# Early load of the last row's x and g, its tokens normalised again on POOL, and new orders for the last three groups

## The diff under test

x and g of the last row get tensors of their own, x_last and g_last, laid over the memory of Wv's parts, and are loaded once the last value projection is done. A new POOL step xl makes the last row's xn from x_last, in place of DVE's step xn; tp reads x_last and g_last. The tails of all five lists are rewritten: among other things tg2 goes ahead of ch0, ts2 ahead of cl0 and to2 ahead of ts0; out7- (the last step of the row before) goes behind tp3, and its store ST- to the end of the transfers ahead of the td steps.

```diff
--- before.py
+++ after.py
@@ TENSOR_TAIL (rewritten whole; its end) @@
-S0.1 P2.2- O3- P1.0- T2.1 P1.1- O2- P0.0- T2.0 T2.2 T1.0 O1- P3.0 P3.1 P3.2 O0- P3.3 P2.0 P2.1 T1.1 P2.2 T0.0 O3
-P1.0 P1.1 O2 P0.0 O1 O0
+P1.0- S1.1 P1.1- O2- T2.0 P0.0- T2.2 T2.1 O1- P3.0 P3.1 P3.2 T1.0 P3.3 T1.1 P2.0 P2.1 P2.2 O0- T0.0 O3 P1.0 P1.1
+O2 P0.0 O1 O0
@@ SCALAR_TAIL (rewritten whole; its end) @@
-ch2- ch1- e0.2 e0.0 ph3.0 ph3.1 ph3.2 ch0- e0.3 ph3.3 ph2.0 ph2.1 e0.1 ph2.2 ph1.0 ch3 ph1.1 ph0.0 ch2 tg3 ch1
-ch0 tg2 tg1 tg0
+e1.1 ch1- e0.1 ph3.0 ph3.1 ph3.2 ch0- ph3.3 ph2.0 e0.0 ph2.1 e0.3 ph2.2 ch3 ph1.0 ph1.1 ch2 ph0.0 tg3 ch1 tg2
+ch0 tg1 tg0
@@ VECTOR_TAIL (rewritten whole; its end) @@
-tt3 m2.1 cl0-- m2.3 m1.1 c3- m0.3 m1.0 m0.2 cl3- m0.1 c2- ri3 ri2 ri1 m0.0 cl2- xn cl1- pw3.0 pw3.1 pw3.2 cl0-
-pw3.3 pd2.0 ri0 pd2.1 c3 pd2.2 pd1.0 cl3 c2 pd1.1 pd0.0 cl2 ts3 cl1 cl0 ts2 ts1 ts0 to1 to3 to0 to2
+m0.0 m0.1 c3- m1.2 ri3 cl3- m2.0 m1.0 m0.2 m2.1 c2- m2.2 cl2- m1.1 ri2 m0.3 cl1- ri1 pw3.0 pw3.1 pw3.2 cl0-
+pw3.3 pd2.0 pd2.1 ri0 pd2.2 c3 c2 cl3 pd1.1 pd1.0 pd0.0 cl2 ts3 cl1 ts2 cl0 ts1 to2 ts0 to1 to3 to0
@@ POOL_TAIL @@
-pl2.2--- pl1.0--- pl0.0--- pl1.1--- res- no1-- root- pl3.0-- pl3.1-- pl3.2-- pl3.3-- no0-- pl2.0-- pl2.1--
-pl2.2-- pl1.0-- pl1.1-- pl0.0-- out0- out1- out2- out3- no0- no1- out4- out5- pl3.0- out6- out7- pl3.1- pl3.2-
-pl3.3- pl2.0- pl2.1- pl2.2- pl1.0- pl1.1- pl0.0- no1 tp2 tp1 no0 tp0 tp3 tr3 tr1 tr0 tr2
+pl2.2--- pl1.1--- pl1.0--- pl0.0--- res- no1-- no0-- pl3.0-- pl3.1-- pl3.2-- pl3.3-- xl pl2.0-- pl2.1-- pl2.2--
+pl1.0-- pl1.1-- pl0.0-- root- out0- no1- out1- tp2 pl3.1- no0- pl3.0- out2- pl3.2- pl3.3- pl2.0- pl2.1- pl2.2-
+out3- pl1.0- pl1.1- out4- pl0.0- out5- out6- no1 tp3 out7- no0 tp0 tp1 tr2 tr1 tr3 tr0
@@ TRANSFER_TAIL @@
-W3-- IW3-- R3-- W2-- IW2-- W1-- R2-- IR3-- W0-- R1-- R0-- W3- IR2-- IW3- R3- IW2- W2- IR2- W0- W1- IR3- R2- R0-
-R1- W3 LX R3 IW3 ST- IR3 IW2 IR2 td1 td3 td0 td2
+W3-- R3-- W2-- IW2-- W1-- IW3-- R2-- IR3-- W0-- R1-- IR2-- R0-- W3- IW3- R3- W2- W1- IR3- R2- R1- IW2- W0- W3
+IR2- R0- R3 IW3 IW2 IR2 IR3 ST- td2 td1 td3 td0
@@ row-end lists @@
-BY_TILE_AT_END = "gelu ya st nm res root out ST".split()
+BY_TILE_AT_END = "gelu ya xn st nm res root out ST".split()
-AT_END = "ty tg ts tr to tp td".split()
+AT_END = "ty tg ts tr to tp td xl ta".split()
@@ -308,6 +308,10 @@
     late.close()
     wq_s = pair("wq", [P, DC, H * E])
     wk_s = pair("wk", [P, DC, KV * E])
+    after_values = ExitStack()
+    x_last = sb("x_last", [P, T, D], F32, after_values)
+    g_last = sb("g_last", [P, T, D], F32, after_values)
+    after_values.close()
     wv_s = pair("wv", [P, DC, KV * E])
     wo_s = pair("wo", [P, H, D])
     xnT = pair("xnT", [P, DC, B * L])
@@ -452,6 +456,7 @@
     y_done, y_taken = sem("y_done"), sem("y_taken")
     last_split = sem("last_split")
     bias_there = sem("bias_there")
+    last_x_in, last_g_in = sem("last_x_in"), sem("last_g_in")
     x_b_in, g_b_in, xn_b_made, gelu_done, res_made = (
         sem("x_b_in"), sem("g_b_in"), sem("xn_b_made"), sem("gelu_done"), sem("res_made"))
     stats3_done, aggr3_done, var3_made, rstd3_made, z_made, out_made, out_stored, pool_chain = (
@@ -620,6 +625,11 @@
                 sp.dma_start(inv_b[use % INV_BUFFERS][:].rearrange("p a g i -> p (a g i)"),
                              i_scratch[n % 2, t:t + 1].rearrange("u a g i -> u (a g i)").to_broadcast([P, P * G])
                              ).then_inc(inv_in[t], 16)
+            elif kind == "LX" and n == B - 1:
+                sp.wait_ge(v_done, max(VALUES_DONE.values()))
+                sp.wait_ge(g_stored, 16 * B)
+                sp.dma_start(x_last[:], x_v[n]).then_inc(last_x_in, 16)
+                sp.dma_start(g_last[:], g_v[n]).then_inc(last_g_in, 16)
             elif kind == "LX":
                 if n:
                     sp.wait_ge(out_made, 2 * n)
@@ -703,12 +713,22 @@
 
             i = TILE_READY["tp", t]
             pool.wait_ge(proj_done, max(PROJECTED["Q", LAST, h] for h in range(G)))
-            pool.wait_ge(g_b_in, 16 * B)
-            pool.wait_ge(x_b_in, 16 * B)
-            nc.gpsimd.tensor_tensor(beta_g[:, t, :], g_b[:, t, :], beta_row, ALU.mult).then_inc(tile_chain_pool, 1)
-            nc.gpsimd.tensor_tensor(gamma_g[:, t, :], g_b[:, t, :], gamma_row, ALU.mult)
+            pool.wait_ge(last_g_in, 16)
+            pool.wait_ge(last_x_in, 16)
+            nc.gpsimd.tensor_tensor(beta_g[:, t, :], g_last[:, t, :], beta_row, ALU.mult).then_inc(tile_chain_pool, 1)
+            nc.gpsimd.tensor_tensor(gamma_g[:, t, :], g_last[:, t, :], gamma_row, ALU.mult)
             pool.wait_ge(tile_chain_pool, i)
-            nc.gpsimd.tensor_tensor(beta_g[:, t, :], beta_g[:, t, :], x_b[:, t, :], ALU.add).then_inc(tile_ready, 1)
+            nc.gpsimd.tensor_tensor(beta_g[:, t, :], beta_g[:, t, :], x_last[:, t, :], ALU.add).then_inc(tile_ready, 1)
+
+        def last_row_normalised():
+
+            pool.wait_ge(last_x_in, 16)
+            pool.wait_ge(res_made, B - 1)
+            for t in range(T):
+                at = norm[:, (B - 1) * T + t, :]
+                last = nc.gpsimd.tensor_scalar(xn_b[:, t, :], x_last[:, t, :], at[:, 0:1], at[:, 1:2],
+                                               ALU.subtract, ALU.mult)
+            last.then_inc(xn_b_made, 1)
 
         def normalised(n, t):
             pool.wait_ge(inv_made, INVERTED["ri", n, t])
@@ -734,6 +754,8 @@
                 tile_root_of(step[1])
             elif step[0] == "tp":
                 tile_factors(step[1])
+            elif step[0] == "xl":
+                last_row_normalised()
             else:
                 out_piece(step[2])(step[1])
 
@@ -1002,6 +1024,7 @@
         def tile_statistics(t):
             i = 3 * TILE_VAR["ts", t]
             dve.wait_ge(tile_gelu, TILE_GELU["tg", t])
+            dve.wait_ge(xn_b_made, B)
             nc.vector.tensor_tensor(res[:, t, :], res[:, t, :], xn_b[:, t, :], ALU.add).then_inc(tile_chain_dve, 1)
             dve.wait_ge(tile_chain_dve, i - 2)
             nc.vector.bn_stats(stats3[:, t, :], res[:, t, :]).then_inc(tile_chain_dve, 1)
```

More of the change, by code:

```diff
@@ L90 @@
 TENSOR_TAIL = """
[L91 to L95, removed]
-S0.1 P2.2- O3- P1.0- T2.1 P1.1- O2- P0.0- T2.0 T2.2 T1.0 O1- P3.0 P3.1 P3.2 O0- P3.3 P2.0 P2.1 T1.1 P2.2 T0.0 O3
-P1.0 P1.1 O2 P0.0 O1 O0
+P3.1--- S3.1-- P3.2--- S3.2-- P3.3--- S3.3-- S3.0-- P2.0--- S2.0-- P2.1--- O0---- P2.2--- S2.3-- S1.3-- S0.3--
+O3--- S2.2-- S2.1-- S1.0-- P1.0--- P1.1--- S0.1-- S1.1-- S0.2-- S1.2-- Q1- S0.0-- K- Q0- O2--- Q3- P0.0--- Q2-
+P3.0-- S3.1- O1--- S3.3- S3.0- S3.2- P3.1-- P3.2-- P3.3-- S2.2- S2.1- O0--- P2.0-- S2.0- P2.1-- S2.3- P2.2--
+S1.1- O3-- S1.3- S1.2- S0.0- S1.0- S0.1- P1.0-- S0.3- P1.1-- S0.2- K Q3 Q1 Q2 Q0 S1.3 S3.3 O2-- S3.1 P0.0-- S3.0
+S3.2 O1-- P3.0- S0.0 P3.1- S2.3 S0.1 O0-- P3.2- P3.3- S1.2 S2.0 S1.0 P2.0- P2.1- S2.2 S0.2 S2.1 P2.2- O3- S0.3
+P1.0- S1.1 P1.1- O2- T2.0 P0.0- T2.2 T2.1 O1- P3.0 P3.1 P3.2 T1.0 P3.3 T1.1 P2.0 P2.1 P2.2 O0- T0.0 O3 P1.0 P1.1
+O2 P0.0 O1 O0
 """
@@ L110 @@
 SCALAR_TAIL = """
[L111 to L115, removed]
-ch2- ch1- e0.2 e0.0 ph3.0 ph3.1 ph3.2 ch0- e0.3 ph3.3 ph2.0 ph2.1 e0.1 ph2.2 ph1.0 ch3 ph1.1 ph0.0 ch2 tg3 ch1
-ch0 tg2 tg1 tg0
+ph2.2--- e3.3-- e3.0-- ph1.0--- ph1.1--- ch3--- ph0.0--- gelu- e2.3-- e0.3-- e2.0-- e2.1-- e1.3-- e2.2-- e1.1--
+e1.2-- e1.0-- ch2--- qh1- e0.1-- e0.0-- e0.2-- kh- ch1--- ph3.0-- ph3.1-- ph3.2-- qh3- qh0- ph3.3-- qh2- ch0---
+e3.3- e3.0- e3.1- ph2.0-- e3.2- ph2.1-- ph2.2-- ch3-- ph1.0-- ph1.1-- e2.1- ph0.0-- e1.3- e1.2- e2.3- e1.1-
+e2.2- e2.0- e1.0- e0.0- kh qh3 ch2-- qh1 ph3.0- qh2 e0.1- e0.3- e0.2- qh0 ph3.1- ch1-- e1.3 e3.3 ph3.2- e3.1
+e3.0 ch0-- e3.2 ph3.3- ph2.0- ph2.1- ph2.2- ch3- ph1.0- e2.0 ph1.1- e1.2 ph0.0- e2.3 ch2- e2.2 e2.1 e0.2 e1.0
+e1.1 ch1- e0.1 ph3.0 ph3.1 ph3.2 ch0- ph3.3 ph2.0 e0.0 ph2.1 e0.3 ph2.2 ch3 ph1.0 ph1.1 ch2 ph0.0 tg3 ch1 tg2
+ch0 tg1 tg0
 """
@@ L127 @@
 VECTOR_TAIL = """
[L128 to L131, removed]
-tt3 m2.1 cl0-- m2.3 m1.1 c3- m0.3 m1.0 m0.2 cl3- m0.1 c2- ri3 ri2 ri1 m0.0 cl2- xn cl1- pw3.0 pw3.1 pw3.2 cl0-
-pw3.3 pd2.0 ri0 pd2.1 c3 pd2.2 pd1.0 cl3 c2 pd1.1 pd0.0 cl2 ts3 cl1 cl0 ts2 ts1 ts0 to1 to3 to0 to2
+c3--- m3.3-- m3.0-- tt3-- cl3--- ya1- m2.0-- m2.3-- m1.3-- m2.2-- m0.3-- m2.1-- c2--- m1.0-- m0.1-- m1.1-- ri3--
+m1.2-- m0.2-- tt2-- ri1-- cl2--- m0.0-- ri2-- ql1- ri0-- tt1-- kl- cl1--- st- ql3- ql0- tt0-- ql2- m3.3- m3.0-
+m3.1- m3.2- cl0--- c3-- tt3- cl3-- ri3- m2.2- m2.1- m2.3- m2.0- c2-- m1.1- m1.3- m1.2- m1.0- m0.1- m0.0- m0.3-
+nm- m0.2- ri1- tt2- kl ql3 cl2-- ql1 tt1- ql2 ri0- m1.3 ql0 m3.3 cl1-- m3.1 m3.0 m3.2 tt0- ri2- cl0-- tt3 m2.3
+m0.0 m0.1 c3- m1.2 ri3 cl3- m2.0 m1.0 m0.2 m2.1 c2- m2.2 cl2- m1.1 ri2 m0.3 cl1- ri1 pw3.0 pw3.1 pw3.2 cl0-
+pw3.3 pd2.0 pd2.1 ri0 pd2.2 c3 c2 cl3 pd1.1 pd1.0 pd0.0 cl2 ts3 cl1 ts2 cl0 ts1 to2 ts0 to1 to3 to0
 """
```

## The computation

```python
# x (B=4, L=512, D=256); 16 query heads, 4 key/value groups of E=128, F=1024
xn = layernorm(x)
q, k, v = xn @ Wq + bq, xn @ Wk + bk, xn @ Wv + bv        # k, v shared by 4 heads each
attn = softmax(q @ k.T / sqrt(E) + causal_mask)
y = gelu(concat_heads(attn @ v) @ Wo + bo)
r = xn + y
s = layernorm(r) * gamma + beta
g = silu(ffn(xn))                                        # ffn: (silu(xn Wg) * (xn Wu)) Wd
out = x + s * g
```

## Baseline

| | |
|---|---|
| median of 3 runs | 619.94 us |
| profiled execution | 620.45 us, span 618.6 us |
| PE busy | 603.6 us (98%) |
| DVE busy | 477.8 us (77%) |
| ACT busy | 429.9 us (69%) |
| POOL busy | 295.5 us (48%) |
| chain that ended last | PE 87%, DVE 5%, ACT 3%, issue 1%, POOL 1%, DMA 1% |

### Profiler output for the unedited kernel

One profiled execution on the slowest core, in us unless ns is written; L12 is line 12 of the kernel. 1 busy time (PEld: TensorE's weight loads), 2 busy tenths in 40 slices (PEclk: granted clock), 3 DMA queues, 4 the chain that ended last, 5 costly groups with the idle time before them and its releaser, 6 DMA issues.

```text
span 618.6 us, 10684 instructions
## 1 busy us (share of the span) xinstructions
PE 603.6 (98%) x3366; PEld 524.4 (85%) x3366; DVE 477.8 (77%) x1126; ACT 429.9 (69%) x1025; POOL 295.5 (48%) x238
## 2 busy tenths in 40 slices
PE   8999999999899999999999999999999999999995
PEld 5888888888787888898989888888889888888984
DVE  7645555533888787887898788889877988998897
ACT  5434444534888787776987787688787777968853
POOL 1000000000046755554689755448985735569882
PEclk9999999999899999999999999999999999999999
DMA  8700131020488889978396977858699786667941
GB/s 271 249 4 34 69 102 68 1 68 1 121 225 232 233 248 257 245 194 222 118 259 206 249 242 208 243 150 228 198 246 277 186 246 153 189 187 222 296 130 34
DMA packets 66758, 110.01 MB, mean 178 GB/s; under 512 B 7312, under 2 KB 44816, under 8 KB 64656
## 3 DMA queue, kind: packets, MB, share of 16 engines
q1 hardware_dynamic: 66128, 108.89, 62.4%
q10 hardware_dynamic: 576, 0.46, 0.2%
HBM read 64.69 MB, written 44.63 MB: 177 GB/s over the span
## 4 chain that ended last, share of the span: by engine, by line
PE 87%; DVE 5%; ACT 3%; issue 1%; POOL 1%; DMA 1%; SPq 1%; POOLq 0%; DVEq 0%; ACTq 0%
PE bank L1141 35%; PE down_ps L1141 16%; PE down_ps L1302 13%; PE down_ps L1201 7%; PE bank L1170 7%; PE bank L1168 7%; PE bank L1252 2%; ACT probs L828 2%; DMA raw<-in_wd 1%; POOL pT_lo L695 1%; DVE res L997 1%; DVE xn_b L977 1%; DVE probs L1051 1%; DVE probs L1074 1%; DVE cT_lo L1107 0%
## 5 line engine op out<-in xcount | busy, mean ns | idle before, releaser
L695 POOL TENSOR_TENSOR pT_lo<-probs,pT_hi 128x512 fp32r<-128x512 f32 x150 | 191.5, 1298 | 75.1 <-ACT pT_hi L838 74.3
L828 ACT ACTIVATE probs<-probs,least 128x384 f32<-128x384 f32 (+3 forms) x240 | 132.3, 554 | 33.3 <-DVE least L1051 32.7
L722 POOL TENSOR_TENSOR probs<-probs,inv 128x512 f32<-128x512 f32 (+1 forms) x30 | 44.0, 1468 | 146.0 <-DVE inv L1060 146.0
L838 ACT ACTIVATE pT_hi<-probs 128x512 fp32r<-128x512 f32 x150 | 90.3, 626 | 11.9 <-PE down_ps L1141 6.6
L1074 DVE STREAM_TRANSPOSE probs<-probs 128x2048 f32<-128x2048 f32 (+3 forms) x60 | 89.7, 1494 | 2.6 <-ACT probs L828 1.8
L1051 DVE CUSTOM_DVE_ANT_1 probs<-bank,mask 128x256 f32<-128x256 f32 (+2 forms) x180 | 69.7, 418 | 15.2 <-PE bank L1141 9.8
L1302 PE MATMUL down_ps<-wo_lo,cT_hi 128*128 128x256 f32 x248 | 71.1, 287 | 1.5 <-DVE cT_lo L1107 1.5
L1302 PE MATMUL down_ps<-wo_hi,cT_lo 128*128 128x256 f32 x248 | 69.7, 281 | 0.0
L1302 PE MATMUL down_ps<-wo_hi,cT_hi 128*128 128x256 f32 x248 | 69.6, 281 | 0.0
L1141 PE MATMUL bank<-kT_lo,qT_hi 128*128 128x384 f32 (+2 forms) x192 | 66.5, 346 | 1.7 <-DVE least L1051 1.7
L1141 PE MATMUL down_ps<-pT_lo,v_hi 128*128 128x512 f32 x160 | 64.9, 406 | 1.3 <-POOL pT_lo L695 1.3
(11 more groups left out here) (164 smaller groups left out, 1501.1 us busy)
## 6 DMA issues: line engine op xcount, KB each, us to landing
p_scratch<-probs SPq DMA_DIRECT2D x15, 1024.0 KB, 4.4
probs<-p_scratch SPq DMA_DIRECT2D x60, 256.0 KB, 4.9
p_scratch<-probs SPq DMA_DIRECT2D x15, 768.0 KB, 5.3
probs<-p_scratch SPq DMA_DIRECT2D x60, 192.0 KB, 4.4
inv_b<-i_scratch SPq DMA_DIRECT2D x32, 256.0 KB, 5.1
p_scratch<-probs SPq DMA_DIRECT2D x15, 512.0 KB, 3.1
probs<-p_scratch SPq DMA_DIRECT2D x60, 128.0 KB, 4.7
p_scratch<-probs SPq DMA_DIRECT2D x15, 256.0 KB, 4.7
```

Of the source, the lines that this page charges most:

```text
L695: nc.gpsimd.tensor_tensor(lo[:].rearrange("p (a n) -> p a n", a=BLOCKS), turned(n, t, j), f32(hi[:]).rearrange("p (a n) -> p a n", a=BLOCK ...
L722: nc.gpsimd.tensor_tensor(p, p, factor, ALU.mult).then_inc(probs_made, 1)
L828: nc.scalar.activation(p, p, ACT.Exp, bias=least[:, u, g:g + 1], scale=-1.0, accum_out=total[:, n * T + t, g:g + 1]).then_inc(exp_done, 1)
L838: nc.scalar.activation(hi[:].rearrange("p (a n) -> p a n", a=BLOCKS), turned(n, t, j), ACT.Copy).then_inc(probsT_hi, 1)
```

## Measured

The kernel needs nearly the same time, 0.29% less.

The changed kernel took 619.41 us (median of 22 runs, 618.24 to 620.59), the kernel before 621.17 us in the runs beside it (22 runs). The ratio is 0.9971, 95% interval 0.9962 to 0.9981: 1.8 us faster. Both times lie above those of the forecast, which starts from the 3 runs with a median of 619.94 us, so the gain is what can be compared.

The account below looks back on a forecast made before the run. TensorE was taken to bound the kernel where the change acts, with DVE's queue ending last in the final stretch. The terms were 0.9 + 0.3 + 0.5 = 1.7 us, 619.94 - 1.7 = 618.2 us, range 616.7 to 620.6.

Parts of the forecast that it names:

- the finish: Final stretch, on DVE: tile 2's statistics fill a 0.41 us gap and its output another; 0.5 us won.
- 0.9 us for taking the normalising off DVE: TensorE's largest wait, an output product's for the context's low part behind DVE's normalising, counted as gone: 0.9 us won.
- no wait is on the reload of the last turned probabilities: Between store and reload: moving the load of x and g away shortens the reload, but wins 0.
- The term for the new orders: TensorE's other 1.5 us of waits: the new orders remove some and add some, 0.3 us net won.
- POOL had room for the normalising: On POOL: the normalising comes much earlier, where POOL has slack, so nothing was charged for it.
- The strongest way to the other side: Rewritten lists make new TensorE waits, the 1.7 us are lost: 621.2 us; chance of over 0.3% slower 0.14.
- The late last piece of the row before: Behind the last group's work on POOL; its store must precede the last row's first gelu; could cost 1.5 us.
- A late reload: In the rewritten lists: one reload coming late makes a new wait on TensorE, which could cost 1.5 us.

## Afterwards

### Why the prediction was right in its time, and where its terms were not

**The time.** 1.7 us of gain were forecast, from 619.94 to 618.2 us; 1.8 us were measured, 619.41 us against 621.17 of the kernel before beside it (ratio 0.9971, 0.9962 to 0.9981). That it fits in sum is luck: one term was far too large and another far too small.

**The main cause is the finish.** Both traces are measured from a common mark, a split of probabilities on POOL near 517 us, up to which the orders are the same: from there to the end of the span the kernel before took 101.89 us and the changed one 99.93, 2.0 us less. From the last product with values to the end of the span they took 11.28 and 9.93 us, and that is 1.35 of the 2.0. With the old order of the final stretch put back alone, the changed kernel took 11.22 us there and its ratio to the kernel before went from 0.9971 to 0.9989; with the new one put alone into the kernel before, that stretch took 10.35 us. The timed intervals of these overlap; the lengths of the stretch do not: over eight traces they repeat within 0.12 us where the orders are alike. The forecast had 0.5 us for it. The mechanism was right: DVE's queue ends last, it had a gap of 0.41 us ahead of the last low part of the context, and tile 2's statistics fill it; with tile 2's output moved forward the queue also no longer ends by waiting for POOL's last root. In the old orders that gave 0.59 us on DVE, about as forecast. Two things were left out of the sum. With tile 2's output done 2 us earlier, fewer stores start together at the end: the stores landed in 1.7 us in the median instead of 2.1, and 0.3 us went from behind DVE's end. And in the new orders DVE's last unbroken stretch starts 0.4 us earlier against TensorE: tile 3's statistics begin 607.47 - 605.88 = 1.6 us before the last product with values starts, against 607.32 - 606.15 = 1.2 us before. The three parts, 0.6, 0.3 and 0.4 us, make up the 1.35. Tile 3's statistics follow ACT's load of the gelu table, in the kernel before and then in the changed kernel:

```profile
604.44 1.28 ACT L801 ACT_TABLE_LOAD   x1
605.74 0.38 ACT L801 ACTIVATE res<-down_ps 128x256 f32<-128x256 f32 x1
```

```profile
604.17 1.28 ACT L823 ACT_TABLE_LOAD   x1
605.46 0.38 ACT L823 ACTIVATE res<-down_ps 128x256 f32<-128x256 f32 x1
```

The load begins as soon as ACT has done the steps in front of it: 607.47 - 604.17 = 3.3 us before the last product with values in the changed kernel, 607.32 - 604.44 = 2.9 us before it in the kernel before. So the order of those steps sets the start of the end. The Trainium skill, page "ScalarE: Activation LUTs", section "What ACT_TABLE_LOAD costs", gives about 1283 ns for one load; the trace agrees, with 1.28 us.

**The step that failed: 0.9 us for taking the normalising off DVE.** I had counted TensorE's wait behind it, 0.91 us, as gone and won. The wait did go. But in the old orders nothing was won: with the early load and the move to POOL alone, the kernel took 101.97 us from the mark to the end against 101.89 (timed 0.9990, 0.9978 to 1.0002). I had written that no wait is on the reload of the last turned probabilities. It was the next limit, hidden behind the normalising: its data came 76.7 us after the mark in both kernels, ACT waited 0.57 us for it, DVE behind ACT 1.28 us, and TensorE 0.73 us in front of the last group's first products. DVE began to split those probabilities 77.5 us after the mark with the normalising ahead of them and 77.4 us without it. The two waits ended at almost the same time, and the list of TensorE's waits names only the one. Nor did taking the load of x and g from between the last store and the reload bring the data sooner: the reloads took 5.0 us in the median instead of 5.8, but the store of 1 MB ahead of them landed in 6.1 us instead of 5.7, and they were issued some 0.4 us later after the mark.

**The term for the new orders was mis-sized, and not separable.** 0.3 us were given to them. In the changed kernel the transposed probabilities of the last group leave for DRAM earlier: the store is issued 578.25 - 517.47 = 60.8 us after the mark, against 579.79 - 516.71 = 63.1 before, and ACT takes up the first reloaded part after 74.0 us instead of 76.7, without a wait for the transfer:

```profile
591.46 1.67 ACT L860 ACTIVATE pT_hi<-probs_last 128x512 fp32r<-128x512 f32 x3
```

That moves the hidden limit at least 2.7 us ahead, and only with it does the move to POOL pay: put back on DVE in the new orders, the normalising made the stretch from the mark to the last product with values 2.2 us longer (timed 0.9991 against 0.9971). Together, the move and the new orders are worth 0.6 us in that stretch, 90.00 us against 90.61; that is the difference of two single executions, and kernels with equal orders differ there by up to 0.4 us, so its size is rough. The new orders also gave the 0.4 us of the finish by which DVE starts earlier.

**What the change gave back.** TensorE's waits from 480 to 612 us still add up to 2.4 us. The largest, 1.2 us, is new: ACT stands 2.34 us at a reload of tile 0's probabilities while the high part of tile 2's context, which TensorE needs first, is queued behind it. With that one step ahead of the other, the ratio to the kernel before was 0.9955 (0.9937 to 0.9972) instead of 0.9971. Another 1.0 us are TensorE's waits for the low parts of the last group's probabilities on DVE. The first three instructions that make them took 4.70 us instead of 2.97 in the kernel before, with POOL at work beside them; the first alone took 2.40 us, as it began 0.04 us after an instruction of 1.90 us on POOL:

```profile
592.11 4.70 DVE L1117 TENSOR_TENSOR pT_lo<-probs_last,pT_hi 128x512 fp32r<-128x512 f32 x3
```

That the new orders let these two meet cost part of the 2.7 us; how much would be won by keeping them apart was not tried.

**What held.** POOL had room for the normalising: it took 4.83 us there, and TensorE never waited for POOL from 480 to 612 us (0.3 us before). The strongest way to the other side had two halves. The late last piece of the row before cost nothing: its store was issued at 599.19 us instead of 589.90 and landed in 3.0 us, before ACT's table load began at 604.17. A late reload did cost something, the 1.2 us just told, but other waits of the same size went.

### What to carry to other kernels

When an instruction is taken out of the way of the limiting engine, look at what arrives just behind it (here a reload that landed at nearly the same time): the gain is only the distance to that next arrival, and the list of the limiting engine's waits doesn't show it. Past the limiting engine's last long work, sum up the queue that ends last with its gaps and with the landing of its stores: filling one gap and spreading the stores was worth 0.9 us here, and removing 4 us of work ahead nothing by itself. In a queue that runs in order, put what is ready ahead of what waits for a transfer.

### What the runs showed of the hardware

DVE's instructions with all operands in SBUF stretched when POOL was at work. The low parts of the last group's probabilities on DVE (instructions, durations min/median/max in ns, first and last start us), in the changed kernel, and then in the kernel before with only the new finish, where POOL had gone idle at 595.4 us:

```profile
L1117 DVE TENSOR_TENSOR pT_lo<-probs_last,pT_hi x4: 677/1226/2400, 592.1 to 597.3; 128x512 fp32r<-128x512 f32 x4
```

```profile
L1094 DVE TENSOR_TENSOR pT_lo<-probs_last,pT_hi x4: 686/690/693, 595.3 to 597.8; 128x512 fp32r<-128x512 f32 x4
```

The longest, 2.40 us, began at 592.11 us, and POOL was then in this one, which began 0.04 us before it:

```profile
592.07 1.90 POOL L742 TENSOR_TENSOR probs_last<-probs_last,inv 128x1024 f32<-128x1024 f32 x1 [1.07 <-DVE inv L1083]
```

POOL's instruction ended at 593.97 us and DVE's at 594.51, 0.54 us later, where such an instruction takes 0.69 us in all with POOL idle. DVE's low parts with one operand in a PSUM bank did not stretch: in the changed kernel four of them, begun from 597.9 to 602.8 us with POOL at work, took 0.68 to 0.69 us. The normalising on DVE shows the same as the first. In the kernel before its four instructions took 0.82 us in the median and 1.95 at most, while POOL ran instructions of 1.89 and 0.78 us back to back; elsewhere it took 0.40 us at the least. So its 4.09 us were in large part time at POOL's side. The Trainium skill, page "SBUF — State Buffer", section "SBUF: two separate sides", says that GpSimd shares a pair of ports with those DVE instructions that have two inputs in SBUF or run in a 2-port mode, and that the one that starts first holds the pair for its whole instruction; the trace agrees, with the 2.40 us above for an instruction with two inputs in SBUF. On POOL the same normalising took 1.21 us for each of its four instructions, against 0.74 us for a product of two tensors of that shape.
